# The largest hidden value taken from integer sums in PSUM, and GpSimd held back during two normalisations

### What is the reference?

```python
def bitnet_linear(x, W, b):
    w_scale = jnp.maximum(jnp.mean(jnp.abs(W)), 1e-05)
    qW = jnp.sign(W) * (jnp.abs(W) > 0.5 * w_scale).astype(W.dtype)
    i_scale = jnp.maximum(jnp.max(jnp.abs(x)), 1e-08) / 127.0
    qx = jnp.clip(jnp.round(x / i_scale), -128.0, 127.0)
    out = jnp.einsum('...i,oi->...o', qx, qW) * (w_scale * i_scale)
    return out + b
...
for Wa, ba in ((W_att0, b_att0), (W_att1, b_att1)):
    kv = bitnet_linear(image_embeds, Wa, ba)
    k = jnp.concatenate([kv, kv], axis=-1)
    scores = jnp.einsum('bse,bpe->bsp', fused, k) * inv_sqrt_e
    attn = jax.nn.softmax(scores, axis=-1)
    fused = fused + 0.1 * jnp.einsum('bsp,bpe->bse', attn, k)
avg_img = jnp.mean(image_embeds, axis=1, keepdims=True)
concatenated = jnp.concatenate([fused, jnp.broadcast_to(avg_img, (b, s, e))], axis=-1)
h = jax.nn.relu(bitnet_linear(concatenated, W_f1, b_f1))
return bitnet_linear(h, W_f2, b_f2)
```

### What does the change do?

The maximum of the hidden layer is taken from the integer sums in PSUM, two banks at a time, before scale, bias and Relu; scale and bias are then applied to the eight maxima. The Relu is not applied to the maxima: where all are negative, the lower limit of the step size takes over. The eight sums get eight banks, the biases move from VectorE to ScalarE, and ScalarE's Relu evictions follow the maxima. GpSimd waits for both normalisations of the first attention layer before the low parts of experts 8 to 15, and for both of the second before those of the output weights. ScalarE makes all high parts of the output weights after the first layer. One semaphore of the image path is replaced by a higher count of another (not shown).

```diff
--- before.py
+++ after.py
@@ -76,7 +76,7 @@
             return PS[0:rows, k, off:off + n]
 
 
-        max_bank = [7, 6, 6, 2, 6, 6]
+        max_bank = [7, 6, 6, 2, 6, 2]
 
 
         CHUNK = 512
@@ -218,6 +218,7 @@
         hmx = eb("hmx", [R, B * FC])
         QA = eb("QA", [R, B])
         f1b = eb("f1b", [R, FC, B])
+        summax = eb("summax", [R, B * FC])
 
 
 
@@ -429,9 +430,14 @@
             pool.wait_ge(S("ld_bl"), 16 * 9)
             pool.wait_ge(S("qx3"), B)
             pool.tensor_tensor(XB[:, :, :], X[:, :, :], rows_b[:, 2, :].unsqueeze(1).to_broadcast([R, NT, C]), ALU.add).then_inc(S("xb"), 1)
-            for e in range(6, E):
+            for e in range(6, 8):
+                weight_low(e)
+            pool.wait_ge(S("p1n"), B)
+            for e in range(8, E):
                 weight_low(e)
             for e in range(0, E, 4):
+                if e == 0:
+                    pool.wait_ge(S("p1n"), 2 * B)
                 pool.wait_ge(S("o_hi"), e // 4 + 1)
                 pool.tensor_tensor(OEl[:, e:e + 4, :], OE[:, e:e + 4, :], OEh[:, e:e + 4, :].bitcast(F32), ALU.subtract).then_inc(S("o_lo"), 1)
 
@@ -657,22 +663,27 @@
                 for b in range(B):
                     act.wait_ge(S("p1_turned"), 2 * l + b + 1)
                     act.activation(PX1[:, b * T:(b + 1) * T], bank(6 + b, rows=KT), ACT.Copy).then_inc(S("p1_tail"), 1)
-            out_high(0)
-            out_high(1)
-
-
+                if l == 0:
+                    for q in range(4):
+                        out_high(q)
+
+
+            act.wait_ge(S("bn_avg"), 1)
+            act.wait_ge(S("osc"), 5)
+            for k in range(FC):
+                last = act.activation(f1b[:, k, :], bank(7, B, k * B), ACT.Identity, bias=bfc[:, k:k + 1], scale=osc[:, 5:6])
+            last.then_inc(S("f1b"), 1)
             act.wait_ge(S("f1b"), 1)
             for n in range(B * FC):
                 b, k = divmod(n, FC)
-                act.wait_ge(S("h_sum"), n + 1)
-                act.activation(HT[:, k, b * T:(b + 1) * T], bank(n % 4), ACT.Relu, bias=f1b[:, k, b:b + 1],
+                act.wait_ge(S("sum_max"), n // 2 + 1)
+                act.activation(HT[:, k, b * T:(b + 1) * T], bank(n), ACT.Relu, bias=f1b[:, k, b:b + 1],
                                scale=osc[:, 5:6]).then_inc(S("h"), 1)
-            out_high(2)
-            out_high(3)
             act.wait_ge(S("sc"), 6)
             for n in range(B * FC):
                 b, k = divmod(n, FC)
                 if n % 2:
+                    act.wait_ge(S("h"), n + 1)
                     act.activation(HT[:, k, b * T:(b + 1) * T], HT[:, k, b * T:(b + 1) * T], ACT.Copy, scale=rinv[:, 5:6], bias=MAGIC)\
                         .then_inc(S("h_rnd"), 1)
 
@@ -1096,24 +1107,30 @@
                     pe.matmul(bank(2 * b), KKt[l][:, b, :], PX1[:, b * T:(b + 1) * T], start=False, stop=True).then_inc(S("upd"), 1)
             hold_clock(5, 6)
             spread_rows(4)
-            for k in range(FC):
-                pe.matmul(bank(k), WQT[5][:, 2 * k, :], unshift[:, :], start=True, stop=False)
+            def hidden_shift(n):
+
+                pe.matmul(bank(n), WQT[5][:, 2 * (n % FC), :], unshift[:, :], start=True, stop=False)
+
+            for n in range(4):
+                hidden_shift(n)
 
             pe.wait_ge(S("qa"), 1)
             for k in range(FC):
-                last = shifted(bank(5, B, k * B), WQT[5][:, 2 * k + 1, :], QA[:, :])
+                last = shifted(bank(7, B, k * B), WQT[5][:, 2 * k + 1, :], QA[:, :])
             last.then_inc(S("bn_avg"), 1)
-            hold_clock(6, 2)
+            for n in range(4, 7):
+                hidden_shift(n)
             for n in range(B * FC):
                 b, k = divmod(n, FC)
                 pe.wait_ge(S("qx4"), b + 1)
-                if n >= 4:
-                    pe.wait_ge(S("h"), n - 3)
-                    pe.matmul(bank(k), WQT[5][:, 2 * k, :], unshift[:, :], start=True, stop=False)
-                pe.matmul(bank(k), WQT[5][:, 2 * k, :], integers(QX[:, b * T:(b + 1) * T]), start=False, stop=True).then_inc(S("h_sum"), 1)
-            hold_clock(7, 8)
+                if n == 7:
+                    pe.wait_ge(S("f1b"), 1)
+                    hidden_shift(7)
+                pe.matmul(bank(n), WQT[5][:, 2 * k, :], integers(QX[:, b * T:(b + 1) * T]), start=False, stop=True).then_inc(S("h_sum"), 1)
+            pe.wait_ge(S("h"), 1)
+            hold_clock(0, 8)
+            pe.wait_ge(S("h"), 3)
             spread_rows(5)
-            pe.wait_ge(S("h"), B * FC)
             for i in range(NT):
                 for k in range(FC):
                     pe.matmul(bank(i // TB, C, (i % TB) * R), unshift[:, 0:R], WQT[6][:, k, :], start=i % TB == 0 and k == 0, stop=False,
@@ -1529,23 +1546,22 @@
             v.tensor_reduce(amax[:, 4:5], avga[:, :], AX.X, ALU.max).then_inc(S("amax"), 1)
             step_size(4)
             quantise(QA[:, :], avg[:, :], 4, S("qa"))
+            v.tensor_tensor(osc[:, 5:6], isc[:, 4:5], wsc[:, 5:6], ALU.mult).then_inc(S("osc"), 1)
             for b in range(B):
                 sl = slice(b * T, (b + 1) * T)
                 quantise(QX[:, sl], FT[:, sl], 4, S("qx4"))
-            link(v.tensor_tensor(osc[:, 5:6], isc[:, 4:5], wsc[:, 5:6], ALU.mult))
-            v.wait_ge(S("bn_avg"), 1)
-            for k in range(FC):
-                last = v.tensor_scalar(f1b[:, k, :], bank(5, B, k * B), osc[:, 5:6], bfc[:, k:k + 1], ALU.mult, ALU.add)
-            last.then_inc(S("f1b"), 1)
-            for n in range(B * FC):
-                b, k = divmod(n, FC)
-                v.wait_ge(S("h"), n + 1)
-                last = v.tensor_reduce(hmx[:, n:n + 1], HT[:, k, b * T:(b + 1) * T], AX.X, ALU.max)
-            link(last)
+            for n in range(0, B * FC, 2):
+                v.wait_ge(S("h_sum"), n + 2)
+                v.tensor_reduce(summax[:, n:n + 2], PS[:, n:n + 2, :], AX.X, ALU.max).then_inc(S("sum_max"), 1)
+            v.wait_ge(S("sum_max"), B * FC // 2)
+            v.wait_ge(S("f1b"), 1)
+            link(v.scalar_tensor_tensor(hmx[:, :].rearrange("p (b k) -> p b k", b=B), summax[:, :].rearrange("p (b k) -> p b k", b=B), osc[:, 5:6],
+                                        f1b[:, :, :].rearrange("p k b -> p b k"), ALU.mult, ALU.add))
             v.tensor_reduce(amax[:, 5:6], hmx[:, :], AX.X, ALU.max).then_inc(S("amax"), 1)
             step_size(5)
             def take_hidden(b):
 
+                v.wait_ge(S("h"), FC * (b + 1))
                 for k in range(0, FC, 2):
                     v.tensor_scalar(HT[:, k, b * T:(b + 1) * T], HT[:, k, b * T:(b + 1) * T], rinv[:, 5:6], MAGIC, ALU.mult, ALU.add)\
                         .then_inc(S("qh"), 1)
```

More of the change, by code:

```diff
@@ L612, in context_step @@
                 if n == 3:
-                    take_linear(1, IMG[:, :], 7, 3, (S("bn1"), 1), S("img"))
+                    take_linear(1, IMG[:, :], 7, 3, (S("bn1"), 1), S("vis"))
                 if n == 4:
                     act.wait_ge(S("sc"), 3)
-                    act.wait_ge(S("img"), 1)
+                    act.wait_ge(S("vis"), 2)
                     act.activation(QI[:, :], IMG[:, :], ACT.Copy, scale=rinv[:, 2:3], bias=MAGIC).then_inc(S("qx2"), 1)
@@ L1393, in context_step @@
                 if t == 5:
-                    v.wait_ge(S("img"), 1)
+                    v.wait_ge(S("vis"), 2)
                     v.tensor_reduce(amax[:, 2:3], IMG[:, :], AX.X, ALU.max, apply_absolute_value=True).then_inc(S("amax"), 1)
```

### What did one profiled run look like?

The page is one execution under the profiler, slowest core; times in us unless marked ns, Lnnn a source line. Parts: engine busy times, 40 slices in busy tenths (PEclk is TensorE's granted clock), DMA queues, the critical chain, the costliest instruction groups (busy, mean ns, idle before and its releaser), DMA issues.

```text
span 299.2 us, 4133 instructions
## 1 busy us (share of the span) xinstructions
PE 247.5 (83%) x1250; PEld 174.4 (58%) x1250; DVE 218.5 (73%) x579; ACT 156.2 (52%) x396; POOL 165.9 (55%) x213
## 2 busy tenths in 40 slices
PE   0568799899869877779887887699999999998990
PEld 0435565546434447565545765486877877786780
DVE  7587667889734799674578969577677678769894
ACT  4035567466544625851608324455564666566780
POOL 5543168844592332494112372856676586657796
PEclk9997779999997999999999989979999999999998
DMA  6599200000000000000000000000000000000000
GB/s 192 106 283 290 62 4 0 0 2 0 1 0 2 0 0 0 3 0 0 3 0 0 2 0 0 2 0 1 0 2 2 0 0 2 1 0 9 21 18 26
DMA packets 16182, 7.75 MB, mean 26 GB/s; under 512 B 3041, under 2 KB 16033, under 8 KB 16161
## 3 DMA queue, kind: packets, MB, share of 16 engines
q1 hardware_dynamic: 14737, 6.40, 8.6%
q10 hardware_dynamic: 1424, 1.10, 1.2%
HBM read 6.97 MB, written 0.52 MB: 25 GB/s over the span
## 4 chain that ended last, share of the span: by engine, by line
PE 39%; DVE 31%; POOL 13%; ACT 8%; issue 4%; DMA 2%; SPq 1%; POOLq 0%; DVEq 0%; ACTq 0%
PE PS L1164 5%; PE PS L1165 5%; PE PS L1166 5%; PE PS L741 4%; POOL PT L406 4%; POOL ACP L463 3%; PE PS L867 2%; PE PS L853 2%; POOL PO L473 2%; PE PS L820 2%; DMA rows_b<-in_L_xattn_bv 2%; DVE ACD L1621 2%; DVE hmx L1543 2%; DVE mx L1317 2%; ACT YS L707 2%
## 5 line engine op out<-in xcount | busy, mean ns | idle before, releaser
L463 POOL TENSOR_TENSOR ACP<-ACP,YS 128x384 f32<-128x384 f32 x48 | 48.5, 1011 | 17.1 <-ACT YS L707 14.7
L707 ACT ACTIVATE YS<-PS,RW 128x384 f32<-128x384 f32 (+2 forms) x96 | 39.9, 473 | 29.7 <-PE PS L1166 24.6
L1621 DVE SCALAR_TENSOR_TENSOR ACD<-PS,RW,ACD 128x128 f32<-128x128 f32 (+2 forms) x88 | 41.4, 471 | 9.3 <-PE PS L1166 6.8
L1164 PE MATMUL PS<-WEh,XTh 128*128 128x512 f32 x96 | 42.6, 444 | 2.6 <-ACT YS L707 2.0
L406 POOL TENSOR_SCALAR PT<-PT 128x512 f32<-128x512 f32 x40 | 25.2, 630 | 27.9 <-ACT PT L551 26.0
L1166 PE MATMUL PS<-WEh,XTl 128*128 128x512 f32 x96 | 39.0, 406 | 0.0
L1165 PE MATMUL PS<-WEl,XTh 128*128 128x512 f32 x96 | 38.8, 405 | 0.0
L1317 DVE TENSOR_REDUCE mx<-PS 128x4 f32<-128x616 f32 x32 | 24.6, 792 | 10.3 <-PE PS L820 10.1
L551 ACT ACTIVATE PT<-PS 128x512 f32<-128x512 f32 x40 | 22.5, 597 | 10.5 <-PE PS L853 9.8
L1164 PEld LDWEIGHTS PS<-WEh,XTh 128*128 128x128 f32 x96 | 18.9, 197 | 7.1 <-ACT YS L707 2.4
L420 POOL TENSOR_TENSOR WEl<-WE,WEh 128x384 fp32r<-128x384 f32 x16 | 16.7, 1067 | 9.5 <-ACT WEh L576 9.5
(11 more groups left out here) (292 smaller groups left out, 565.2 us busy)
## 6 DMA issues: line engine op xcount, KB each, us to landing
WE<-in_L_ffn_q_proj SPq DMA_DIRECT2D x4, 256.0 KB, 4.8
WE<-in_L_ffn_k_proj SPq DMA_DIRECT2D x4, 256.0 KB, 4.9
WE<-in_L_ffn_v_proj SPq DMA_DIRECT2D x4, 256.0 KB, 5.1
OE<-in_L_ffn_o_proj SPq DMA_DIRECT2D x4, 256.0 KB, 5.0
X<-in_x SPq DMA_DIRECT2D x2, 256.0 KB, 3.2
WL<-in_L_xattn_W_f ACTq DMA_DIRECT2D x1, 512.0 KB, 5.0
out<-X SPq DMA_DIRECT2D x8, 64.0 KB, 1.5
WL<-in_L_xattn_W_f ACTq DMA_DIRECT2D x1, 256.0 KB, 5.1
```

Of the source, the lines that this page charges most:

```text
L463: added = pool.tensor_tensor(acc, first, part(e), ALU.add)
L707: last = act.activation(YS[:, slot, base + off:base + off + z - a], bank(2 + n % RING, z - a, off), ACT.Copy, scale=w[:, t, e:e + 1])
L1164: pe.matmul(bank(k), xh, wh, start=True, stop=False)
L1621: ins = v.scalar_tensor_tensor(acc, src, w, acc, ALU.mult, ALU.add)
```

### How fast was the old version?

| what | before |
|---|---|
| time, median of 3 runs | 299.27 us (299.0 to 299.77) |
| profiled execution, its time | 301.38 us |
| profiled execution, its span | 299.2 us |
| TensorE matmul busy | 247.5 us (83%) |
| VectorE busy | 218.5 us (73%) |
| ScalarE busy | 156.2 us (52%) |
| GpSimd busy | 165.9 us (55%) |
| chain that ended last | PE 39%, DVE 31%, POOL 13%, ACT 8%, issue 4% |
| maxima of the hidden values (L1543) in that chain | 5.38 us |

### What happened to the run time?

Change in run time: -1.1%.

| kernel | time, median (lowest to highest) | ratio to before, 95% interval |
|---|---|---|
| before | 299.52 us (299.0 to 301.67, 4 runs) | |
| changed | 296.51 us (295.34 to 298.4, 4 runs) | 0.989 [0.9851, 0.9929] |
| changed, measured again | 297.35 us (295.67 to 298.73, 12 runs), beside 299.83 us before (298.19 to 301.82, 29 runs) | 0.9928 [0.9902, 0.9953] |

The account below looks back on a forecast made before the run. The prediction took latency along one dependent chain through all engines, not throughput, as the bound: 299.27 - 0.8 (first layer) - 1.45 (hidden layer) = 297.0 us, range 296.2 to 298.2.

Parts of the forecast that it names:

- First layer, forecast 0.8 us: First attention layer: first normalisation on VectorE falls from 1.62 to 0.80 us with GpSimd held back; chain gains about 0.8 us.
- The postponed pieces: GpSimd's eight held-back weight subtractions, 1.07 us each, were to fit before the second layer's normalisations.
- Largest hidden value, forecast 1.25 us sooner: Hidden layer: VectorE's maxima from PSUM end near 161.35 instead of 162.8; the largest value is known about 1.25 us sooner.
- The start was read rightly: Hidden layer: VectorE's paired maxima from PSUM were to begin near 156.4.
- the four reductions of two PSUM banks: Hidden layer: VectorE reduces PSUM in four pairs of 1024 elements, estimated at 1.23 us a pair, 4.9 us in all.
- The added small operation: Hidden layer: one small operation added by the change was to take back 0.2 us.
- Behind the scale, forecast 0.2 us gained: Hidden layer's rounding: ScalarE's first half (2 of its 0.64 us) bounds the chain instead of VectorE's share, adding 0.2 us.
- the evictions end just when the scale arrives: Hidden layer: ScalarE's Relu evictions trail the maxima and end near 163.1, just when the new scale arrives, so they hide.
- VectorE's four tiles: VectorE's rounding, 2.35 us for four beside GpSimd's output-weight subtraction (1.57 for the first two), was no longer to bound the chain.
- the way to a slower kernel: TensorE idles about 1.5 us before the maximum, its clock halves, output product and transposes double: about 300.8 us; slower 0.05.
- The sum, 2.25 us forecast: Whole kernel: 0.8 us from the first layer and 1.45 us from the hidden layer, 299.27 to 297.0 us.

### Why the prediction held, and where its terms were off

The main cause of the measured gain is twofold. The first part is a VectorE multiplication that no longer meets GpSimd: 0.87 us. The second is a maximum that is taken from the integer sums in PSUM, so that eviction and maximum run side by side: 1.49 us, of which 0.13 is given back behind it. Together they are 2.23 us in the traces, and they need a third part: ScalarE's work on the output weights had to leave its queue ahead of the rounding, without which 1.05 us are lost again. The kernel went from 299.52 to 296.51 us (ratio 0.989 [0.9851, 0.9929]), and in a second measurement with more runs from 299.83 to 297.35 us (0.9928 [0.9902, 0.9953]).

- **First layer, forecast 0.8 us.** The step was that the first normalisation falls from 1.62 to 0.80 us once GpSimd holds its weight subtractions back. It did, the second fell from 1.39 to 0.80 us, and the layer got 0.87 us shorter. With GpSimd's wait alone taken out again, both long times and the 13.17 us of the layer came back. The postponed pieces ended ahead of the next normalisations, as forecast.
- **Largest hidden value, forecast 1.25 us sooner.** It came 1.49 us sooner. The start was read rightly (3.24 us after the largest input value of `f1`). The mis-sized term is the four reductions of two PSUM banks: I set 1.23 us for one and 4.9 us for four. (The two rows that I named for it, 0.80 us for 616 elements and 0.68 us for 512, give 1.27 to 1.33 us; the 1.23 does not follow from them.) One is 1.22 us long, but each starts before the one ahead has ended, so four took 4.62 us, 1.155 us each. The added small operation took back 0.26 us, not 0.2. With the maxima taken from the evicted tiles instead, and all else kept, the largest value came 1.30 us later: that is the part of this idea, and the early biases and the eight banks together have 0.19 us.
- **Behind the scale, forecast 0.2 us gained.** This step failed: 0.13 us was lost. I had the evictions end just when the scale arrives, so that they hide, and two of ScalarE's tiles (1.28 us) stand where VectorE's two (1.57 us) stood. But the maximum was faster than I took it to be, and the evictions weren't: the scale was ready at 160.96, and ScalarE started to round at 161.16, 0.20 us late. The exchange of the maximum took 0.07 us longer. From the start of the rounding to the output product it took 1.50 us instead of 1.63: 0.13 us gained there and not the 0.29 us by which my two terms differ (I counted 0.2 of it), for the two tiles take ScalarE 1.36 us, and the product starts 0.14 us later. VectorE's four tiles did fall from 2.35 to 1.67 us, and they no longer bound the chain, as forecast.
- **What the output weights are for.** I priced the move of ScalarE's high parts by VectorE's slowed rounding only. Its real worth is ScalarE's queue: with the hidden layer's change alone, GpSimd not held back and two high parts left behind the evictions, the rounding started 1.26 us after the scale, the hidden layer gained 0.31 us in the trace instead of 1.36, and the kernel took 299.99 us, not measurably faster than before (1.0 [0.9969, 1.0031]). A gap that had hidden 1.18 us of other work was used up by the change itself.
- **The other side, TensorE at half clock.** I had named about 1.5 us of idle time and then half the clock as the way to a slower kernel. It didn't come: the idle time ahead of the maximum was 1.02 us, and the granted clock was 1.00 (2.4 GHz) through both stretches. With the maxima taken from the evicted tiles TensorE idled 3.21 us there, the clock was then 0.50 (1.2 GHz) for some 3 us, and 32 small matmuls took 3.17 us against 1.95.
- **The sum, 2.25 us forecast, 2.23 us in the traces.** That it is so close is luck: the misses (0.07 us too little in the first layer, 0.24 us too little up to the largest hidden value, 0.33 us too much behind it) nearly cancel. The profiled spans differ by 5.2 us, but 3.0 us of that lie where nothing changed: 1.03 us ahead of the first layer and 1.95 us behind the routing weights, and a second profile of the very same program has 116.22 us there, not 114.00.

### What carries over to other kernels?

Where one scale needs the largest value of a linear layer and the activation keeps the order of values, take the maximum from the raw sums, ahead of the eviction, and scale the few maxima afterwards. Each maximum must be taken over values that share one positive scale and one bias. Before a chain on one engine is shortened, list what other queues had hidden in its gap; that work must move first, or most of the gain is gone (here 1.05 of 1.36 us). To judge a change of 1%, cut both traces at the same instructions and count only the stretches that it acts on: the whole spans of two single profiles can differ by more than the change.

### What did the runs show of the hardware?

VectorE's wait on GpSimd doesn't go by the size of its operation. In the kernel with the hidden layer's part alone, where GpSimd's subtractions run behind the new scale, a product of one element per partition, with both inputs in SBUF (the on-chip memory outside PSUM), took 1.23 us and ended at 165.89, just when GpSimd's subtraction ended (165.88); in the changed kernel, with GpSimd idle, it took 0.15 us. Below are GpSimd's row, the long product, and the short one. The multiplication of 616 elements lost 0.82 and 0.59 us, the sum of 384 elements in the product stage loses 0.82 us or nothing. Each lost less than GpSimd's own operation beside it takes (1.0 to 1.5 us).

```profile
164.42 1.46 POOL L437 TENSOR_TENSOR OEl<-OE,OEh 128x512 fp32r<-128x512 f32 x1
164.66 1.23 DVE L1573 TENSOR_TENSOR osc<-isc,wsc 128x1 f32<-128x1 f32 x1
```

```profile
162.55 0.15 DVE L1578 TENSOR_TENSOR osc<-isc,wsc 128x1 f32<-128x1 f32 x1
```

The page "SBUF — State Buffer" of the Trainium skill, in its section "SBUF: two separate sides", describes a port pair that VectorE and GpSimd share as an exclusive lock, "not a bandwidth split": whichever starts first has it for its whole instruction and the other waits, and on VectorE's side this concerns operations with two SBUF inputs, beside a GpSimd operation that reads SBUF, and operations in a two-port mode. This case's traces agree: the added time is up to about one GpSimd operation, the one-element product shows it best with 1.08 us, and a copy out of PSUM (0.68 us with and without GpSimd) shows none of it. The rounding, with one SBUF input, is slowed too: 2.35 and 2.69 us for four tiles beside GpSimd, 1.67 us without it. GpSimd pays as well: 1.07 us a piece beside the normalisations, 0.96 us (eight in 7.69 us, in the second profile of the changed kernel) without them; the piece that met both normalisations of the kernel before took 1.56 us.

Whether such a meeting happens can be a matter of one execution. The first sum of the product stage took 1.38 us in five of six profiles and 0.56 us in one; two of the six are of one program, the changed kernel, and they have one form each.
